# Squared lengths picked in a projection bank, and relative scores as float32 matmuls of 32 rows in four row groups

## The chip, the cores and the metric

The kernel runs on one core of one Trainium2 chip, written engine by engine with semaphores: PE (TensorE), DVE (VectorE), ACT (ScalarE), POOL (GpSimd) and SP (SyncE), the last only issuing DMAs. The metric is the device time of one execution in microseconds. The kernel before took 2570.69 us, the median of three runs (2564.87 to 2573.41).

## The reference

The input has 8 batches of 512 tokens of width 128, all float32. Two layers follow each other, each an attention and an expert part with residual and layer norm.

```python
# layer 0, attention: 16 heads of 64, inverse squared distances as weights
P = X @ W_in + b_in                                # Q, K, V, G of each head
W = (1e-4 + cdist(Q, K)) ** -2;  W = W / (1e-4 + W.sum(-1))
H = G * (W @ V);  x = layernorm(X + H @ W_out + b_out)   # cdist: sqrt(|q|^2 + |k|^2 - 2 q.k)
# layer 0, experts: each of 48 takes its top 128 tokens; gelu between two matmuls; scatter-add
# layer 1, attention: 16 heads of 8, relative positions
q, k, v = xn @ Wq + bq, xn @ Wk + bk, xn @ Wv + bv;  p = pe @ Wp
content = (q + u_bias) @ k.T;  pos = relative_shift((q + v_bias) @ p.T)
attn = softmax((content + pos) * 8 ** -0.5);  out = (attn @ v) @ Wo + bo
# layer 1, experts: a gate over 8, two of them computed: silu(x @ w0.T + b0), silu(x @ w1.T + b1)
```

## The kernel before

**First layer, attention** (`dist_*`). The work is cut into 32 units, four heads of one batch each (`u`, `NG` = 4 units a batch). In unit u PE computes the distances of unit u in four steps (`distances`, L290 with six bf16 rows of squared lengths, L295 with 64 rows of float32), the gates of u-1, the squared lengths of u+1 (`square_rows`, L262), queries and keys of u+2 (L249), values (L276), applies the weights of u-1 (`apply_pair`, L312) and sums them (`sum_weights`, L324); after a batch's last unit it projects out (L334). DVE clamps distances (`clamp`, L420) and reads the banks; ACT takes logarithms (L570), squares for u+2 (L554, L555), then four sigmoids (L575) between two table loads, and at the start of its unit inverts the sums of u-2 (`invert`, L581, L583); POOL squares the weights (L640) and adds halves (L645). Squared lengths are split into three bf16 parts: a high part on ACT (`rows_high`, L561), the rest on DVE (`rows_rest`, L426), a middle part on ACT (L565), and the combined rows on DVE (`rows_parts`, L432), which SP sends by DMA to the rows that L290 reads.

The uses of PSUM banks for projections are listed in order (`dist_prj_uses`), and `dist_banks` gives each a bank: two in turn, save for those in `SHARED_BANKS` (L138). There `rows` has the bank `sums`, in which also the second half of the values and the weights' sums stand, and `square_rows` waits, beside that bank's last reader, for `sums_logged` of u-2 (L257), which ACT gives in `invert`.

**Experts** (`experts_*`): 48 in order, with weights loaded seven ahead by SP, rows gathered and added back by POOL's indirect DMAs. After the eighth, each engine runs a side job for the next layer (`beside_*`): PE turns bias rows into columns and computes the position projection (L1169); it is split into bf16 parts (`split_*`), which SP writes to DRAM and loads as `c_PR`.

**Second layer, attention** (`rel_*`). One step per head, 16 heads a batch, 128 heads (`WORK`); all engines walk through the same steps, and a head is at several stages at once: positions in step w, scores in step w + `LEAD` (4), transposes one step later, `apply` and `fold` one more. Position scores go from PSUM to `c_U` (ACT, L1494), to DRAM (ACT's queue, L1500) and come back shifted as `c_SK` (SP, L1283, `fetch`); DVE adds them to the content scores and takes the maximum (L1667), subtracts it (L1674, POOL for the first quarter, L1317), PE transposes (L1409), ACT takes the exponential (L1507), PE applies it (`apply`, L1420, four column groups) and folds (L1428).

The two score matmuls (L1390, L1397) work on stacks: heads have 8 rows, and to reach float32's precision each is laid out as 48 rows of bf16 parts (`STACK`), two heads in one 128-row operand. ACT and DVE split q + u, q + v and k into high, middle and low parts (`split_high`, `split_left`, `split_middle`, `split_low`), SP writes 18 parts a batch to DRAM (`stack_parts`, L1109) and loads twice six stacks (`load_stacks`, L1275), the first half at step 14 of the batch before, the second at step 4.

`rel_plan` gives the order of the side work of a batch: `begin` pieces (sum of the experts' four accumulators, norm, q, k, parts, v) one per step in the first half of steps 0 to 10 of the batch before, `finish` pieces (heads, output, norm, feed-forward, mix, norm, store) one per step in the second half, from the step after a batch's last `apply`. All small PSUM results share one bank (`j_ps`) in the order `J`.

Of the kernel before, what the change touches and what calls it, by code (L numbers as in the profile page):

```python
# [13 lines left out]
P = 128  # L14
# [123 lines left out]
SHARED_BANKS = {("rows",): "sums", ("values", 0): "values", ("values", 1): "sums"}  # L138

def dist_banks():
# [3 lines left out]
    for use in PRJ:  # L145
        name = SHARED_BANKS.get(use[:1] if use[0] == "rows" else (use[0], use[-1]))
# [77 lines left out]
def dist_pe(e, k, d):  # L224
# [160 lines left out]
def dist_dve(e, k, d):  # L385
# [122 lines left out]
    for u in range(UNITS + 3):  # L508
# [4 lines left out]
        if before:  # L513
            keep_gate(u - 1, 0)
            keep_gate(u - 1, 1)
        if after:
            rows_rest(u + 1)
        if now:
            clamp(u, 1)
        if u + 2 < UNITS and (u + 2) % NG == 0:  # L520
            keep_x((u + 2) // NG)
        if after:
            rows_parts(u + 1)
        if before:
            gate(u - 1, 0)
# [21 lines left out]
def dist_act(e, k, d):  # L547
# [115 lines left out]
NB = 8  # L663
# [187 lines left out]
def experts_sp(e, k, x, beside):  # L851
    for i in range(EX + 2):
        if i + NB - 1 < EX:
            expert_weights(e, k, x, i + NB - 1)
        if i == NB:
            beside(e)
# [74 lines left out]
def experts_act(e, k, x, beside):  # L931
    for i in range(EX + 2):
# [12 lines left out]
        if i == NB:  # L945
            beside(e)
# [42 lines left out]
HB = H1 // 2  # L989
STACK = 6 * DH  # L990
SCALE = float(DH) ** -0.5
WORK = B * H1
LEAD = 4
NU, NK = 2, 4
NE = 8
SPLITS = ((0, 0, 0, 1, 1, 2), (0, 0, 0, 1, 1, 2), (0, 1, 2, 0, 1, 0))

def rel_plan():

    begin = ("sum", "sum_dev", "x2", "dev", "xn", "xnt", "q", "k", "mid", "v", "send")
# [16 lines left out]
    uses = [("cols",), ("p",)] + first  # L1019
# [5 lines left out]
    banked = ("cols", "p", "xnt", "q", "k", "v", "heads", "out", "x3t", "f0", "f1", "f2", "f3", "fold")  # L1025
# [826 lines left out]
```

## Time and profile before

| | us |
|---|---|
| runs, median of 3 | 2570.69 |
| profiled execution, its own time | 2584.37 |
| span, first to last instruction | 2582.6 |
| first attention, 0 to 1154: PE busy | 986.7 |
| experts, 1290 to 1442: POOL busy | 122.4 |
| second attention, 1493 to 2583: PE, DVE busy | 854.9, 794.3 |

In the timeline an instruction's idle time before it stands in brackets, with what ended it; "issue" means that the trace shows no data that came at that moment.

### The profile page before, as it was taken

The page shows a single profiled execution, that of the slowest core. Times are in us where ns is not written, and L with a number is a line of the kernel's source. Part 1 is how long each engine was busy: PE and PEld are TensorE (multiplying, and loading weights), DVE is VectorE, ACT ScalarE, POOL GpSimd, SP SyncE. Part 2 cuts the span into 40 slices and gives each one's busy share as a digit, 9 for nine tenths or more (in the row PEclk, how much of TensorE's full clock was granted, in tenths as well). Part 3 has the DMA queues.
Part 4 walks back from the last instruction along what each step waited for, and adds up shares of the span by engine and source line. Part 5 has one row for each costly group of instructions (what it writes and reads, how often), then busy time and mean ns, then how long its engine had stood idle before and what let it go on. Part 6 is the DMA issues. An engine that isn't in the chain of part 4 may idle for free. (4 is left out here: it accounts for less than half of the span.)

```text
span 2582.6 us, 31882 instructions
## 1 busy us (share of the span) xinstructions
PE 1965.5 (76%) x10891; PEld 989.4 (38%) x10891; DVE 1632.4 (63%) x3614; ACT 1440.6 (56%) x1707; POOL 1167.9 (45%) x705
## 2 busy tenths in 40 slices
PE   6889898989899898951076257878887877878885
PEld 2234232323233242320055124544545454535453
DVE  4556655556656665628932245868686877777775
ACT  4766666767766666620043145656565656556662
POOL 1777777777777777752088211212121212111220
PEclk9899898989999898975588668989898898989997
DMA  4201001010101010112087399998999898989991
GB/s 96 76 18 31 19 19 30 18 30 14 27 19 31 18 27 18 26 34 49 0 174 140 68 290 326 300 328 274 321 289 319 286 317 298 302 276 313 283 307 45
DMA packets 217227, 377.93 MB, mean 146 GB/s; under 512 B 55622, under 2 KB 153708, under 8 KB 200684
## 3 DMA queue, kind: packets, MB, share of 16 engines
q1 hardware_dynamic: 171756, 235.11, 32.6%
q10 hardware_dynamic: 36864, 134.50, 14.5%
q0 software_dynamic: 8448, 6.30, 1.8%
q8 instruction: 88, 1.44, 0.2%
q14 instruction: 71, 0.58, 0.1%
HBM read 187.60 MB, written 169.87 MB: 138 GB/s over the span
## 5 line engine op out<-in xcount | busy, mean ns | idle before, releaser
L640 POOL TENSOR_TENSOR a_S<-a_S 128x1024 f32<-128x1024 f32 x256 | 476.9, 1894 | 322.1 <-ACT a_S L575 322.1
L1317 POOL TENSOR_SCALAR x<-x,c_MX 128x512 f32<-128x512 f32 x128 | 200.1, 1563 | 882.0 <-DVE c_MX L1667 882.0
L420 DVE TENSOR_SCALAR a_S<-ps 128x1024 f32<-128x1024 f32 x256 | 301.6, 1220 | 213.1 <-PE ps L295 213.1
L1667 DVE CUSTOM_DVE_ANT_0 x<-ps,c_SK 128x512 f32<-128x512 f32 x512 | 333.2, 686 | 141.8 <-DMA c_SK<-shift_dram 69.4
L1507 ACT ACTIVATE c_EX<-ps,eps_cols 128x1024 f32<-128x1024 f32 x256 | 284.6, 1112 | 239.7 <-PE ps L1409 189.1
L1494 ACT ACTIVATE c_U<-ps 128x512 f32<-128x512 f32 x512 | 279.4, 595 | 182.3 <-PE ps L1390 135.8
L1409 PE MATMUL ps<-ident,x 128*128 128x128 f32 x2048 | 293.9, 291 | 80.7 <-issue 39.3
L570 ACT ACTIVATE a_S<-a_S,eps_cols 128x2048 f32<-128x2048 f32 x128 | 249.3, 1995 | 128.0 <-DVE a_S L420 128.0
L1409 PEld LDWEIGHTS ps<-ident,x 128*128 128x128 f32 x2048 | 255.8, 151 | 149.0 <-issue 94.5
L645 POOL TENSOR_TENSOR a_W<-a_S 128x1024 f32<-128x1024 f32 x128 | 312.5, 2472 | 0.0
L295 PE MATMUL ps<-a_QP,a_KP 64*128 64x512 f32 x1024 | 288.6, 687 | 0.0
L1390 PE MATMUL ps<-c_PR,c_QV 128*128 128x512 bf16 x512 | 209.5, 411 | 86.4 <-DMA c_KR<-stack_dram 71.0
L312 PE MATMUL ps<-a_S,a_V 128*64 128x512 f32 x1024 | 239.5, 609 | 10.2 <-POOL a_S L640 9.4
L575 ACT ACTIVATE a_S<-a_S,a_ln_eps 128x2048 f32<-128x2048 f32 x128 | 245.8, 1990 | 0.4
L1397 PE MATMUL ps<-c_KR,c_QU 128*128 128x512 bf16 x512 | 205.7, 404 | 37.8 <-DVE c_MX L1667 37.8
L249 PE MATMUL ps<-a_XT,a_W_in 128*128 128x512 f32 x384 | 192.3, 624 | 4.4 <-DVE a_XT L393 2.5
L1674 DVE TENSOR_SCALAR x<-x,c_MX 128x512 f32<-128x512 f32 x384 | 162.7, 480 | 1.6
L1390 PEld LDWEIGHTS ps<-c_PR,c_QV 128*128 128x128 bf16 x512 | 61.0, 119 | 246.7 <-issue 110.2
L1420 PE MATMUL ps<-c_EX,c_V 128*32 128x512 f32 x1024 | 153.5, 675 | 0.3 <-ACT c_EX L1507 0.3
L1681 DVE COPY c_OT<-ps 128x512 f32<-128x512 f32 x128 | 88.0, 688 | 95.2 <-PE ps L1420 95.2
L1428 PE MATMUL ps<-c_fold,c_OT 128*128 128x9 f32 x1024 | 131.6, 256 | 17.4 <-DVE f_PRE L1610 6.7
L295 PEld LDWEIGHTS ps<-a_QP,a_KP 64*128 64x128 f32 x1024 | 100.8, 213 | 108.1 <-issue 108.1
(236 smaller groups left out, 2608.4 us busy)
## 6 DMA issues: line engine op xcount, KB each, us to landing
shift_dram<-c_U ACTq DMA_DIRECT2D x256, 513.0 KB, 8.0
c_SK<-shift_dram SPq DMA_DIRECT2D x128, 1024.0 KB, 9.1
stack_dram<-c_PART SPq DMA_DIRECT2D x150, 128.0 KB
a_RR<-a_RC SPq DMA_DIRECT2D x256, 64.0 KB, 2.0
e_W<-in_L_ffn_W SPq DMA_DIRECT2D x48, 256.0 KB, 3.5
j_A<-acc_dram SPq DMA_DIRECT2D x32, 256.0 KB, 12.5
acc_dram<-zeros SPq DMA_DIRECT2D x24, 256.0 KB, 3.5
c_QV<-stack_dram SPq DMA_DIRECT2D x32, 192.0 KB, 12.3
```

Of the source, the lines that this page charges most:

```text
L295: t = e.matmul(score_ps[odd][:, j, :], d.KP[halves[odd], s, pr, sl * P:(sl + 1) * P], d.QP[halves[odd], s, pr, :], start=False, stop=True)
L312: t = e.matmul(values[halves[odd], :], d.V[:, s, n, h, :], d.S[:, s, h, n, :], start=n == 0, stop=n == NT - 1)
L420: e.tensor_scalar(d.S[:, s, 2 * pr + odd, 2 * half:2 * half + 2, :], score_ps[odd][:, :, :], TINY, None, ALU.max).then_inc(d.clamped, 1)
L570: e.activation(flat, flat, ACT.Ln, bias=zero).then_inc(d.logged, 1)
L575: e.activation(flat, flat, ACT.Sigmoid, scale=-0.5, bias=d.ln_eps[:, 0:1]).then_inc(d.sigmoids_made, 1)
L640: e.tensor_tensor(w, w, w, ALU.mult).then_inc(d.squared, 1)
L645: e.tensor_tensor(d.W2[:, h, :, :], d.S[:, s, h, 0:2, :], d.S[:, s, h, 2:4, :], ALU.add).then_inc(d.added, 1)
L1390: e.matmul(c.u_ps[n % 2], c.QV[:, cl % 2, g, n * P:(n + 1) * P], c.PR[:, h // 2, :], start=True, stop=True).then_inc(c.u_made, 1)
L1409: t = e.transpose(c.t_ps[:, j, n * P:(n + 1) * P], c.TS[:, w % 2, n, jb * P:(jb + 1) * P], k.ident[:, :])
L1494: e.activation(c.U[:, i, n, 1:T + 1], c.u_ps[n % 2], ACT.Copy).then_inc(c.u_kept, 1)
L1507: e.activation(c.EX[:, w % 2, 2 * half:2 * half + 2, :], c.t_ps[:, :, :], ACT.Exp, scale=SCALE, bias=zero).then_inc(c.exps_made, 1)
L1667: e.tensor_tensor_reduce(c.TS[:, s, n, :], c.c_ps[n % 2], c.SK[:, w % NK, n, :], 1.0, -3.0e38, ALU.add, ALU.max, c.MX[:, s, n:n + 1]).then ...
```

## The change

In the first layer the squared lengths use a projection bank in turn, without the wait for `sums_logged`; the second gate of a unit takes the bank `values`. DVE clamps step 1 ahead of `rows_rest` and gates ahead of `rows_parts`; ACT takes `rows_high` ahead of `invert`.

In the second layer stacks, parts and their DRAM buffers go. q and k are projected twice, with `Wq` and `Wk` and with copies of them whose column halves are exchanged, so that each group of four heads stands in two different groups of 32 rows. k (and p) is multiplied by four masks, each of which keeps one head in each group of 32 rows; a score is then one float32 matmul of 32 rows. Quarters n = 0 and 2 use copy 0, 1 and 3 copy 1, and successive steps take heads from successive row groups (`head_of`, `rows_of`). `LEAD` is 5.

```diff
-SHARED_BANKS = {("rows",): "sums", ("values", 0): "values", ("values", 1): "sums"}
+SHARED_BANKS = {("gate", 1): "values", ("values", 0): "values", ("values", 1): "sums"}
...
     def project(use, part):
+        if part == 3 and pr == 1 and u:
+            e.wait_ge(d.gated, 2 * u)
...
     def square_rows(u):
         bank = bank_of(("rows", u))
-        if u >= 3:
-            e.wait_ge(d.sums_logged, u - 2)
         e.wait_ge(d.squared_in, 4 * (u + 1))
...
     def apply_pair(u, pr):
         if pr == 0:
             e.wait_ge(d.prj_read, PRJ["values", u, 1] + 1)
+            e.wait_ge(d.prj_read, PRJ["gate", u, 1] + 1)
... (DVE)
+        if now:
+            clamp(u, 1)
         if after:
             rows_rest(u + 1)
-        if now:
-            clamp(u, 1)
         if u + 2 < UNITS and (u + 2) % NG == 0:
             keep_x((u + 2) // NG)
+        if before:
+            gate(u - 1, 0)
         if after:
             rows_parts(u + 1)
-        if before:
-            gate(u - 1, 0)
... (ACT)
+        if after:
+            rows_high(u + 1)
         if 2 <= u < UNITS + 2:
             invert(u - 2)
-        if after:
-            rows_high(u + 1)
...
-LEAD = 4
+LEAD = 5
+def head_of(w):
+    b, at = divmod(w, H1)
+    return b, NR * (at % NR) + at // NR
+def rows_of(w, copy):
+    g = (w % NR + 2 * copy) % NR
+    return slice(RQ * g, RQ * g + RQ), (w % H1) // NR
...
-    begin = ("sum", "sum_dev", "x2", "dev", "xn", "xnt", "q", "k", "mid", "v", "send")
+    begin = ("sum", "sum_dev", "x2", "dev", "xn", "xnt", "q0", "q1", "k0", "k1", "v")
... (experts' side job, DVE; PE projects p twice)
-    split_left(e, c, 2, 5, 0, ("p",)).then_inc(c.j_read, 1)
-    split_low(e, c, 2, 0)
+    for copy in range(2):
+        e.wait_ge(c.j_made, J["p", copy] + 1)
+        for r in range(NR):
+            t = e.tensor_scalar(c.PM[:, copy, r, :], c.j_ps, c.mask[:, r:r + 1], None, ALU.mult)
+        t.then_inc(c.j_read, 1)
... (PE)
     def positions(w, n):
-        e.matmul(c.u_ps[n % 2], c.QV[:, cl % 2, g, n * P:(n + 1) * P], c.PR[:, h // 2, :], start=True, stop=True
-                 ).then_inc(c.u_made, 1)
+        b, copy, use = w // H1, n % 2, 4 * w + n
+        rows, r = rows_of(w, copy)
+        e.matmul(c.u_ps[n % 2], c.QV[rows, b % 2, copy, n * P:(n + 1) * P], c.PM[rows, copy, r, :],
+                 start=True, stop=True).then_inc(c.u_made, 1)
     def scores(w, n):
-        e.matmul(c.c_ps[n % 2], c.QU[:, cl % 2, g, n * P:(n + 1) * P], c.KR[:, cl % 2, g // 2, :],
-                 start=True, stop=True).then_inc(c.s_made, 1)
+        e.matmul(c.c_ps[n % 2], c.QU[rows, b % 2, copy, n * P:(n + 1) * P], c.KM[rows, b % 2, copy, r, :],
+                 start=True, stop=True).then_inc(c.s_made, 1)
... (DVE; the splits of q and k on ACT and DVE go)
+        if name in ("q0", "q1"):
+            e.tensor_scalar(as_tiles(c.QU[:, b % 2, copy, :]), in_tiles(c.j_ps), c.cols[:, at:at + 1], None, ALU.add)
+            e.tensor_scalar(as_tiles(c.QV[:, b % 2, copy, :]), in_tiles(c.j_ps), c.cols[:, at + 1:at + 2], None, ALU.add
+                            ).then_inc(c.j_read, 1)
+        if name in ("k0", "k1"):
+            for r in range(NR):
+                t = e.tensor_scalar(c.KM[:, b % 2, copy, r, :], c.j_ps, c.cols[:, at:at + 1], c.mask[:, r:r + 1],
+                                    ALU.add, ALU.mult)
+            t.then_inc(c.j_read, 1)
... (SP; the 18 writes and 12 loads a batch go, with their waits)
-def stack_parts(e, k, c, n):
-    def load_stacks(cl):
```

## Rows read from the trace of the kernel before

**Rows 1.** Windows by stage: us, busy us of each engine, clock, DMA share, GB/s

```profile
0.00:1154.00 1154.00, 986.71 (x4513) 381.23 (x4513) 662.29 (x825) 748.77 (x593) 806.34 (x435) 0.92 0.12 30
...
1290.00:1442.00 152.00, 102.37 (x883) 75.14 (x883) 45.30 (x161) 59.00 (x198) 122.41 (x96) 0.87 0.72 138
...
1493.00:2583.00 1090.00, 854.92 (x5424) 521.69 (x5424) 794.25 (x2493) 625.70 (x902) 213.37 (x160) 0.89 0.90 287
```

**Rows 2.** Waits, 0 to 1154: us in total, times, longest

```profile
PE ps L262 <- issue: 113.1, 22, 5.1
```

**Rows 3.** Timeline of one unit, from 461.77: start, us, engine, line

```profile
461.77 0.40 PE L290 MATMUL ps<-a_QR,a_KR 6*128 6x512 bf16 x4
462.10 1.99 PE L295 MATMUL ps<-a_QP,a_KP 64*128 64x512 f32 x8
...
470.36 0.69 ACT L581 ACTIVATE a_RC<-ps,eps_cols 128x512 f32<-128x512 f32 x1
...
471.14 1.93 PE L262 MATMUL ps<-a_SQ,a_pick 128*32 128x512 f32 x8 [5.14 <-issue]
...
473.55 3.32 PE L295 MATMUL ps<-a_QP,a_KP 64*128 64x512 f32 x8
```

**Rows 4.** Windows of three successive units (PE, PEld, DVE, ACT, POOL)

```profile
154.50:188.60 34.10, 28.95 (x128) 9.96 (x124) 19.71 (x22) 23.18 (x19) 24.64 (x12) 0.90 0.07 17
188.60:230.10 41.50, 36.36 (x193) 17.22 (x191) 19.71 (x22) 30.57 (x23) 31.97 (x20) 0.92 0.06 14
230.10:257.10 27.00, 27.00 (x129) 9.83 (x128) 22.84 (x36) 16.33 (x17) 18.96 (x9) 1.00 0.14 39
```

**Rows 5.** Timeline, in the unit from 230.1 and after it

```profile
247.73 0.72 ACT L554 ACTIVATE a_SQ<-a_QP,eps_cols 128x512 f32<-128x512 f32 x1 [4.97 <-DVE a_KP L404]
...
258.82 1.89 POOL L640 TENSOR_TENSOR a_S<-a_S 128x1024 f32<-128x1024 f32 x1 [9.77 <-ACT a_S L575]
```

**Rows 6.** Waits, 1493 to 2583

```profile
PE ps L1390 <- DMA c_KR<-stack_dram: 71.0, 8, 21.3
DVE x L1667 <- DMA c_SK<-shift_dram: 69.4, 17, 7.7
```

**Rows 7.** Windows: a batch; a quiet step; two steps at a batch's change; a full step

```profile
1870.60:2003.00 132.40, 106.44 (x681) 65.75 (x682) 100.53 (x316) 78.85 (x114) 26.67 (x20) 0.90 0.97 306
1956.00:1962.30 6.30, 6.06 (x44) 3.92 (x44) 5.18 (x17) 4.37 (x6) 1.56 (x1) 1.00 1.05 364
1975.00:2003.00 28.00, 15.97 (x86) 10.56 (x86) 10.85 (x35) 8.79 (x12) 3.13 (x2) 0.74 1.04 335
2034.70:2045.60 10.90, 7.17 (x42) 4.07 (x42) 9.60 (x35) 4.28 (x9) 1.56 (x1) 0.84 1.03 293
```

**Rows 8.** Timeline of PE in the quiet step (first of four score matmuls)

```profile
1955.99 0.38 PE L1390 MATMUL ps<-c_PR,c_QV 128*128 128x512 bf16 x1
...
1956.85 1.04 PE L1409 MATMUL ps<-ident,x 128*128 128x128 f32 x8
1957.82 1.06 PE L1420 MATMUL ps<-c_EX,c_V 128*32 128x512 f32 x8
1958.82 0.39 PE L1390 MATMUL ps<-c_PR,c_QV 128*128 128x512 bf16 x1
```

**Rows 9.** Groups by line, whole span: busy us, mean ns, idle before

```profile
L411 DVE TENSOR_SCALAR a_GT<-ps,a_b_cols 128x512 f32<-128x512 f32 x64 | 44.9, 742 | 2.2 <-PE ps L249 2.1
L1218 DVE SCALAR_TENSOR_TENSOR c_RES<-ps,c_cols,c_PART 128x512 f32<-128x512 f32 x25 | 18.0, 747 | 26.1 <-ACT c_PART L1209 19.4 <-PE ps L1352 6.7
```

**Rows 10.** Timeline of the second layer's start

```profile
1461.20 2.07 PE L1352 MATMUL ps<-j_A,c_Wq 128*128 128x512 f32 x2 [1.27 <-DVE j_A L1560]
...
1470.33 11.49 SPq L1109 DMA_DIRECT2D stack_dram<-c_PART  x18
...
1493.11 1.03 PE L1390 MATMUL ps<-c_PR,c_QV 128*128 128x512 bf16 x2 [21.27 <-DMA c_KR<-stack_dram]
```

**Rows 11.** DMA issues: count, KB each, median us to landing

```profile
stack_dram<-c_PART SPq DMA_DIRECT2D x150, 128.0 KB
```

More of the change, by code:

```diff
@@ L145, in dist_banks @@
     for use in PRJ:
-        name = SHARED_BANKS.get(use[:1] if use[0] == "rows" else (use[0], use[-1]))
+        name = SHARED_BANKS.get((use[0], use[-1]))
         if name is None:
@@ L928, in experts_pe, with experts_act @@
             beside(e)
-def experts_act(e, k, x, beside):
+def experts_act(e, k, x):
     for i in range(EX + 2):
@@ L1054, in rel_first_buffers @@
     c.t_made, c.pv_made = sem("c_t_made"), sem("c_pv_made")
-    c.hi_made = [sem(f"c_hi_made{n}") for n in range(3)]
-    c.mid_made = [sem(f"c_mid_made{n}") for n in range(3)]
     c.u_kept, c.exps_made = sem("c_u_kept"), sem("c_exps_made")
@@ L1103, in row_of @@
     return ap.rearrange("(a e) -> a e", a=1)
-def stack_parts(e, k, c, n):
-    to = k.stack_dram[n].rearrange("(h j e) t -> j h e t", j=6, e=DH)
-    for j, part in enumerate(SPLITS[n]):
-        e.dma_start(to[j], c.PART[:, n, part, :]).then_inc(c.parts_moved, 16)
 def rel_first_sp(e, k, c):
@@ L1159, in beside_pe @@
     for n, src in enumerate((2, 3, 1, 4, 5)):
-        t = e.matmul(c.j_ps[:, n:n + 1], c.rows[:, src, :], k.ones[0:1, 0:1], start=True, stop=True)
+        e.matmul(c.j_ps[:, n:n + 1], c.rows[:, src, :], k.ones[0:1, 0:1], start=True, stop=True)
+    for n, src in enumerate((2, 3, 1)):
+        for to, at in ((0, D // 2), (D // 2, 0)):
+            t = e.matmul(c.j_ps[to:to + D // 2, 5 + n:6 + n], c.rows[:, src, at:at + D // 2], k.ones[0:1, 0:1],
+                         start=True, stop=True)
     t.then_inc(c.j_made, 1)
@@ L1167, in beside_pe @@
     e.wait_ge(c.loaded, LOADED)
-    e.wait_ge(c.j_read, 1)
-    e.matmul(c.j_ps, c.Wp[:, :], c.peT[:, :], start=True, stop=True).then_inc(c.j_made, 1)
-def beside_act(e, k, c):
-    e.wait_ge(c.j_made, 2)
-    e.wait_ge(c.zero_made, 1)
-    split_high(e, c, 2, 5)
-    split_middle(e, c, 2, ("p",))
+    for copy in range(2):
+        e.wait_ge(c.j_read, J["p", copy])
+        e.matmul(c.j_ps, c.Wp[:, copy, :], c.peT[:, :], start=True, stop=True).then_inc(c.j_made, 1)
 def beside_dve(e, k, c):
@@ L1291, in rel_sp @@
         b = step // H1
-        if step < WORK and step % H1 == LEAD:
-            load_stacks(2 * b + 1)
         if step % H1 == H1 - 4 and b + 2 < B:
@@ L1297, in rel_sp @@
             piece(p)
-        if step % H1 == H1 - 2 and b + 1 < B:
-            load_stacks(2 * b + 2)
         if 0 < step <= WORK:
@@ L1349, in piece @@
             t.then_inc(c.j_made, 1)
-        if name == "q" or name == "k":
+        if name in ("q0", "q1", "k0", "k1"):
             side(p)
-            e.matmul(c.j_ps, (c.Wq if name == "q" else c.Wk)[:, :], c.XNT, start=True, stop=True).then_inc(c.j_made, 1)
+            e.matmul(c.j_ps, (c.Wq if name[0] == "q" else c.Wk)[:, int(name[1]), :], c.XNT, start=True, stop=True
+                     ).then_inc(c.j_made, 1)
         if name == "v":
@@ L1793, in two_layers_kernel @@
         k.shift_dram = [dram(f"shift_dram{j}", (T, T + 1)) for j in range(NK)]
-        k.stack_dram = [dram(f"stack_dram{j}", (H1 * STACK, T), BF16) for j in range(3)]
         k.ident, k.ones, k.eps = sb("ident", [P, P]), sb("ones", [P, P]), sb("eps_cols", [P, 4])
```

166 lines of the change are left out of this document (53 added, 113 removed).

## The prediction, made before the changed kernel ran

> **What bounds the kernel now.** I read the stages first [rows 1]: the first attention layer takes 1154 of the span's 2582.6 us with the DMA engines at 0.12, the experts 152, the second attention layer 1090 with the DMA engines at 0.90. The change touches the two large ones, and each has its own limit.
>
> In the first layer the waits view holds one entry that belongs to no hand-over of data: PE in front of L262, `square_rows`, 22 times, 113.1 us, never more than 5.1 [rows 2]. The timeline of one unit shows what it is [rows 3]: PE has finished the gate projections at 466.0, but L262 starts at 471.14, right after ACT's L581 (470.36, 0.69). Both use the bank `sums`: `square_rows(u+1)` waits for `sums_logged`, and ACT gives that in `invert(u-2)`, behind the four sigmoids of the unit before. The wait costs a second time: L295 takes 3.32 us behind it and 1.99 in the same unit ahead of it, as the granted clock falls. The unit windows give the sum of both [rows 4]: a unit with the wait takes 34.1 us at clock 0.90, one that also projects a batch out 41.5, and the one after it, for which ACT had time to catch up, 27.0 at clock 1.00 with PE never idle. So the trace holds the unit without the wait: 7.1 us shorter.
>
> In the second layer the waits name the stacks [rows 6]: 71.0 us of PE for `c_KR<-stack_dram` in 8 waits, one of them the 21.3 us of the start [rows 10], and 69.4 us of DVE for `c_SK<-shift_dram`, mostly in the same places. The windows of one batch tell the kinds of step apart [rows 7]: the batch takes 132.4 us; a quiet step 6.3, in which PE is busy 6.06; a step full of side work 10.9, in which DVE is busy 9.60; and the two steps at which the next batch's stacks come in 28.0 together, at clock 0.74. In the quiet step PE is one chain [rows 8]: four score matmuls, 0.86 us to the next line, eight transposes, 0.97, apply, 1.00, four scores again.
>
> **The change, part by part, against the profiled execution.** Its span is 2582.6, its own time 2584.4.
>
> *Rows of the first layer.* `square_rows` moves to a projection bank and loses its wait for `sums_logged`; the second gate takes its place in the bank `values`. Of the 22 waits each is worth 34.1 - 27.0 = 7.1 us [rows 2, 4]: 156 us. What is late next? ACT: its sigmoids and table load still end some 8.5 us into a unit (470.3 - 461.8 in [rows 3]); `rows_high` then needs the bank, made long before, then the inversion (now behind it), `rows_middle` and the logarithms follow, about 11 us into the unit. In the unit of 27.0 the squares of the unit after next wait 4.97 us for DVE, until 247.73, 17.6 into the unit [rows 5]; the inversion and two logarithms (2.0 each) fit between 11 and there, so the sigmoids start where they start in that unit. POOL: it began its unit at 258.82, that is 28.7 after PE's unit began at 230.1 [rows 5], and is busy 24.6 [rows 4]; it ends at 53.3, and PE wants its sums at 27.0 + 25.1 = 52.1. So about every second unit is late by 1.2, and after a batch's output (7.4 us of PE) there is room again: some 11 us over the stage. The new waits ride on work done earlier: `gated` is given at the end of the unit before, three us ahead of the second gate projection, and the `values` bank is read by then; DVE stands at `rows_rest` until ACT's copy of the bank, which comes about when its second clamp ends. Sum: 156 - 11 = **145 saved**. Bounds: 165, if POOL never holds; 100, if the DVE order costs 2 us in each unit.
>
> *The side job among the experts.* SP loses 8 stack transfers, which stood ahead of weights; POOL is busy 122.4 of 152 us there, issuing and gathering [rows 1], and it sets the pace through them, so nothing comes back. DVE gets eight multiplications of 128x512 out of PSUM in place of three operations, 8 x 0.74 - 3 x 0.75 = 3.7 us more [rows 9], beside POOL's lead: I take **+2** (0 to 4). The dropped memsets of POOL lie beside the routing: nothing.
>
> *Start of the second layer.* The stack writes (11.49 us of issue from 1470.33), the loads and their landing go, and four projections stand there in place of two. Each takes 2.07 at the low clock, the DVE behind it 1.4 (two operations) or 2.8 (four) [rows 9, 10]. From 1461.2: q 2.07 + 1.4, again 3.5, k 2.07 + 2.8, again 4.9, v 2.1: first scores at about 1479 to 1481 for 1493.1. **13 saved.**
>
> *Stacks within a batch.* 18 writes and 12 loads each batch: in all 150 x 128 KB [rows 11] and, by the code, 96 loads of 48 x 4 rows of 1 KB, together 38 of the stage's 313 MB (287 GB/s over 1090 us, [rows 1]). The two steps of 28.0 us would be 6.3 + 6.0: 15.7 saved [rows 7]. What is left for DMA fits: the share falls from 0.97 by an eighth.
>
> *Float32 scores.* Here the trace shows no such operation: 32 rows, 128 columns of weights, four row groups. Nearest rows: four bf16 matmuls in four row groups take 0.40 together, so four groups run side by side; eight records of L295 (each float32 matmul leaves two records), in two row groups, take 1.99, four rounds [rows 3]; eight of L1420, in four column groups, take 1.06, two rounds, and 1.00 to the next line [rows 8]. So the second record of each matmul also runs beside the others' in either case, and a round costs (1.99 - 1.06) / 2 = 0.46. I take L1420 with 0.1 more for 128 weight columns, 1.1 for 0.86 now, and 0.06 for one more change of shape: 0.27 a half, **0.55 a step**. Bounds: 0 a step (groups of four stay at 0.86), 5.5 a step (all eight records one after another, 8 x 0.46 for 0.86, twice). In the 11 steps of 16 that PE sets it shows, +5.9; beside DVE's steps it is covered.
>
> The Trainium skill, "TensorE: Matmul & The Clock Gate", Part 3, says that matmuls start and end strictly in program order. If the two records of a matmul are neighbours in the program, four matmuls in four groups need five rounds by that rule, and 1.06 us for L1420 speaks against it; the rule stays as a rival below, since each score matmul, unlike L1420's, has its own semaphores. "TensorEngine Tiling (Array Packing)", Key Properties, says that a change of tiling mode drains the engine; the 0.97 in front of L1420, where eight transposes that last 1.04 in all with their tail would let the next line start after 0.88, agrees.
>
> *DVE in a batch.* Four plus eight operations at 0.70 to 0.74 for the twelve reads of q0, q1, k0, k1 (L411 is the like one), less six splits of 0.75 (L1218 and, alike, L1229) [rows 9]: 8.4 - 4.5 = +3.9, and DVE sets those steps (k0 falls together with the output's moments). The hand-over between ACT and DVE in the q step goes, -1.4 (from 0, if PE's wait for the bank stays, to -3). ACT has room.
>
> Batch: 132.4 - 15.7 + 5.9 + 3.9 - 1.4 = 125.1, 7.3 less. Six middle batches 44, the first, with its start-up, 3; the last has no successor, so no stall, only 11 x 0.55 = +6. LEAD 5 for 4 puts one more step into the drain, +4. Stage: -13 - 47 + 6 + 4 = **-50**.
>
> Sum: 2584.4 - 145 + 2 - 50 = 2391. The profiled execution lies 13.7 above the median of the runs shown (2570.7), so timed runs should give **2378 us**, 0.925 of before. Likeliest case's own range: 2340 to 2415.
>
> **Rivals.**
> 1. *The scores' rounds go in order.* Mechanism: the second record of each matmul holds up the next group's first, because every one of them carries its own wait and signal. Five rounds for two: +3 x 0.46 = 1.4 a half, 2.8 a step in place of 0.55. On the 11 PE steps +25 a batch, on the others perhaps half, +6: 8 x 31 = +245 on the sum: 2378 + 245 = 2623, slower than before. It decides from 1.6 us a step on. For it: no row has waits between grouped float32 matmuls. Against it: the third matmul of L290 has a wait of its own (L286) and the four still take 0.40. It is also what the page's strict order gives. 5 in 100.
> 2. *The second layer gives nothing back*: SK fetches, 1 MB each, still come late at a batch's change, since joins and moments stay there, and DVE's k0 step grows to 11: the 50 vanish, 2428. For it: DVE waits 69.4 us on SK. Against: the stacks alone filled the queue there. 17 in 100.
> 3. *The second layer goes to its engines' floor.* DVE is busy 100.5 of the 132.4 in that batch; with 104.4 and good overlap a batch takes 115, another 10 x 7 = 70: 2308. For it: PE's slow clock behind the stalls goes everywhere. Against: the 10.9 steps are DVE's own. 10 in 100.
> 4. *The first layer's wait moves* to POOL or to DVE's new order, and only a third of 145 comes: 2475. 7 in 100. With nothing at all the change would not do what it says there: 2523, 1 in 100.
>
> **How the numbers follow.** Forecast 60, rivals 5, 17, 10, 8. Less than 0.3% (about what a measurement of this kernel can tell from nothing, 8 us) can only come from a mix of rivals 1 and 4. Faster 0.94, same 0.01, slower 0.05. Range for 8 in 10: from rival 3's side, 2315, to past rival 2, 2450.
>
> **What would show it.** First layer: all plain units 27 to 28.2 us at clock 1.00, no wait in front of `square_rows`, ACT or POOL free of new gaps. Second layer: the four score matmuls' eight records within 1.1 to 1.25 us, quiet steps 6.7 to 6.9, no step pair of 28, batches 120 to 129; DMA share about 0.85. The prediction is wrong if quiet steps pass 7.5, if units stay above 30, or if batches still end in waits for SK.

## The result, and the profile of the changed kernel

The changed kernel takes **2454.3 us** (median of 3 runs, 2450.1 to 2456.2) for 2570.7: ratio 0.955, interval 0.9515 to 0.9581. Repeated later in five rounds beside the kernel before it gave 0.9546 (0.9527 to 0.9565). The prediction had 2378 (0.925) and a range of 2315 to 2450. The direction was right, the gain was 116 us for the 193 foretold, and the time lies just outside the range.

Its profiled execution took 2456.2 us (span 2454.4), 128.2 less than the profiled execution before, and 1.9 above its own median where that of before lay 13.7 above: 12 of the 76 us of the miss are this difference, 65 are in the terms. By stage, in us of the two profiled executions:

| stage | before | after | change | predicted |
|---|---|---|---|---|
| first layer | 1154.2 | 1040.4 | -113.8 | -145 |
| routing, experts, start of the second layer | 338.9 | 332.7 | -6.2 | -11 |
| second layer from its first scores on | 1089.5 | 1081.3 | -8.2 | -37 |

The windows by stage, answering to [rows 1]: PE's share rises in both layers (0.86 to 0.91, 0.78 to 0.87), so does the clock (0.92 to 0.97, 0.89 to 0.92). The DMA engines' share falls in the second, from 0.90 to 0.82, and stays near 0.12 in the first.

```profile
0.00:1040.00 1040.00, 944.41 (x4513) 372.40 (x4513) 722.18 (x824) 742.35 (x593) 813.97 (x435) 0.97 0.13 33
1190.00:1335.00 145.00, 99.05 (x857) 71.16 (x855) 45.43 (x153) 53.73 (x185) 113.62 (x87) 0.86 0.68 130
1373.00:2454.00 1081.00, 937.64 (x6478) 530.15 (x6476) 831.73 (x2536) 606.97 (x860) 213.41 (x160) 0.92 0.82 258
```

**First layer.** The waits of PE there, for those of [rows 2]: the 113.1 us in front of `square_rows` are one wait of 2.3. A new one leads the list, PE's sums (L325) for POOL's additions (L646).

```profile
PE ps L325 <- POOL a_W L646: 40.1, 18, 8.2
PE ps L290 <- DVE a_S L421: 18.8, 19, 1.9
...
PE ps L262 <- issue: 2.3, 1, 2.3
```

Four successive units, for those of [rows 4] (first the one that projects a batch out): 36.0, 31.8, 28.0, 26.8, together 122.7, where four took 136.6 before. Only the last of them is the plain unit that the prediction had everywhere.

```profile
538.30:574.33 36.03, 33.92 (x194) 16.62 (x191) 22.59 (x22) 31.51 (x23) 34.42 (x20) 1.00 0.07 17
574.33:606.17 31.84, 29.15 (x130) 10.41 (x130) 26.32 (x36) 15.68 (x16) 16.86 (x9) 0.95 0.15 40
606.17:634.19 28.02, 26.53 (x128) 9.47 (x125) 21.33 (x22) 23.84 (x20) 25.08 (x12) 1.00 0.10 25
634.19:660.95 26.76, 26.55 (x128) 9.50 (x124) 21.60 (x22) 21.73 (x19) 24.64 (x12) 1.00 0.09 22
```

The timeline of the unit of 31.8 shows why. DVE's L433 (`rows_parts`) begins at 586.62, lasts 5.13 us and ends at 591.75, just after POOL's four additions. The third clamp (L421) stands behind it, PE's L290 waits for the clamp, and the distances behind that run at 2.91 for 1.99.

```profile
581.88 9.31 POOL L646 TENSOR_TENSOR a_W<-a_S 128x1024 f32<-128x1024 f32 x4
...
586.62 5.13 DVE L433 SCALAR_TENSOR_TENSOR a_R<-a_part,a_cut,a_res 128x512 bf16<-128x512 bf16 x1
...
592.93 0.39 PE L290 MATMUL ps<-a_QR,a_KR 6*128 6x512 bf16 x2 [1.95 <-DVE a_S L421]
594.07 0.39 PE L290 MATMUL ps<-a_QR,a_KR 6*128 6x512 bf16 x2 [0.74 <-DVE a_S L421]
594.38 2.91 PE L295 MATMUL ps<-a_QP,a_KP 64*128 64x512 f32 x8
```

In the unit with a projection out (here one of an earlier batch) and in the one of 28.0, PE waits for its sums instead (L325):

```profile
319.74 1.92 PE L325 MATMUL ps<-a_W,ones 128*32 128x512 f32 x16 [2.13 <-POOL a_W L646]
...
632.33 1.92 PE L325 MATMUL ps<-a_W,ones 128*32 128x512 f32 x16 [1.49 <-POOL a_W L646]
```

**Second layer.** No wait for a stack is left, and none of DVE for SK. PE in the quiet step, for [rows 8]: the score matmuls leave eight records in two rounds, 1.14 us in all, 1.07 to the next line; the step takes 7.1.

```profile
2231.12 0.69 PE L1331 MATMUL ps<-c_PM,c_QV 32*128 32x512 f32 x1
2231.13 0.69 PE L1341 MATMUL ps<-c_KM,c_QU 32*128 32x512 f32 x1
...
2231.67 0.59 PE L1341 MATMUL ps<-c_KM,c_QU 32*128 32x512 f32 x1
2232.19 1.09 PE L1353 MATMUL ps<-ident,x 128*128 128x128 f32 x8
2233.21 1.07 PE L1364 MATMUL ps<-c_EX,c_V 128*32 128x512 f32 x8
```

Windows of a batch and of its longest step, for [rows 7]: the batch takes 132.6 (before 132.4) although the two steps of 28.0 are now 14.2; at offset 5 (the step's number in its batch, from 0) stands a long step, 12.9 in the mean, here at clock 0.72, in which PE waits 4.1 us behind DVE's mixing of the output.

```profile
1859.90:1992.50 132.60, 115.57 (x814) 65.47 (x813) 105.63 (x323) 76.04 (x108) 26.67 (x20) 0.92 0.83 267
...
2163.00:2175.00 12.00, 7.89 (x51) 4.52 (x43) 9.08 (x29) 3.69 (x7) 1.56 (x1) 0.72 0.55 167
```

### The profile page after: what moved, and what is told of

The parts are those of the page before. It is cut to its first block, busy times and chain, and to the rows that moved or that the text cites. A ratio compares the mean times of both kernels' runs of the same rounds, so it can differ in the third digit from the quotient of the medians.

```text
span 2454.4 us, 33803 instructions
## 1 busy us (share of the span) xinstructions
PE 2014.8 (82%) x11961; PEld 992.8 (40%) x11961; DVE 1738.3 (71%) x3669; ACT 1410.7 (57%) x1657; POOL 1154.8 (47%) x701
## 4 chain that ended last, share of the span: by engine, by line
PE 40%; DVE 23%; POOL 17%; issue 8%; ACT 7%; DMA 3%; SPq 1%; ACTq 0%; DVEq 0%; POOLq 0%
POOL a_S L641 9%; PE ps L1331 7%; POOL a_W L646 6%; PE ps L295 5%; DVE x L1609 5%; PE ps L1353 5%; PE ps L1364 4%; PE ps L251 3%; PE ps L1372 3%; PE ps L313 3%; DVE x L1616 3%; PE ps L335 3%; ACT a_S L571 2%; DVE c_KM L1511 2%; DMA shift_dram<-c_U 2%
## 5 line engine op out<-in xcount | busy, mean ns | idle before, releaser
L641 POOL TENSOR_TENSOR a_S<-a_S 128x1024 f32<-128x1024 f32 x256 | 486.1, 1930 | 200.0 <-ACT a_S L576 200.0
L421 DVE TENSOR_SCALAR a_S<-ps 128x1024 f32<-128x1024 f32 x256 | 301.3, 1218 | 172.1 <-PE ps L295 171.6
L1353 PEld LDWEIGHTS ps<-ident,x 128*128 128x128 f32 x2048 | 242.4, 148 | 198.8 <-issue 170.0
L1331 PE MATMUL ps<-c_PM,c_QV 32*128 32x512 f32 x1024 | 313.5, 672 | 7.0 <-ACT c_U L1426 7.0
L646 POOL TENSOR_TENSOR a_W<-a_S 128x1024 f32<-128x1024 f32 x128 | 307.4, 2433 | 0.0
L1341 PE MATMUL ps<-c_KM,c_QU 32*128 32x512 f32 x1024 | 305.6, 657 | 0.0
L295 PE MATMUL ps<-a_QP,a_KP 64*128 64x512 f32 x1024 | 264.0, 635 | 0.0
L1372 PE MATMUL ps<-c_fold,c_OT 128*128 128x9 f32 x1024 | 129.7, 254 | 32.8 <-DVE f_PRE L1552 11.5
L1331 PEld LDWEIGHTS ps<-c_PM,c_QV 32*128 32x128 f32 x1024 | 88.6, 192 | 142.0 <-issue 76.6
L1372 PEld LDWEIGHTS ps<-c_fold,c_OT 128*128 128x128 f32 x1024 | 126.6, 194 | 46.9 <-issue 34.0
```

The costliest lines, as they stand in the source:

```text
L295: t = e.matmul(score_ps[odd][:, j, :], d.KP[halves[odd], s, pr, sl * P:(sl + 1) * P], d.QP[halves[odd], s, pr, :], start=False, stop=True)
L421: e.tensor_scalar(d.S[:, s, 2 * pr + odd, 2 * half:2 * half + 2, :], score_ps[odd][:, :, :], TINY, None, ALU.max).then_inc(d.clamped, 1)
L641: e.tensor_tensor(w, w, w, ALU.mult).then_inc(d.squared, 1)
L646: e.tensor_tensor(d.W2[:, h, :, :], d.S[:, s, h, 0:2, :], d.S[:, s, h, 2:4, :], ALU.add).then_inc(d.added, 1)
L1331: e.matmul(c.u_ps[n % 2], c.QV[rows, b % 2, copy, n * P:(n + 1) * P], c.PM[rows, copy, r, :], start=True, stop=True).then_inc(c.u_made, 1)
L1341: e.matmul(c.c_ps[n % 2], c.QU[rows, b % 2, copy, n * P:(n + 1) * P], c.KM[rows, b % 2, copy, r, :], start=True, stop=True).then_inc(c.s_m ...
```

## The experiments

Ratios are to the kernel before on the same chip, whose median there was 2576 to 2582 us. Two lengths are read from each profiled execution: the end of the first layer (1040.4 in the changed kernel, 1047.5 in its repetition) and the second layer from its first scores on (1081.3 and 1078.8). "Batch" is the mean of batches 2 to 6 (131.5 before, 130.8 after).

**The two parts.** e1 applies only the parts of the diff up to line 610 to the kernel before, e2 only the rest.

> Only the first layer's part of the change (rows in a projection bank, the second gate in the bank of the values, the new orders of DVE and ACT); the second layer is the one before, with its stacks. If the two parts add up: the first layer ends at about 1040 us as in the changed kernel, the rest lasts as long as before (1428), the timed run is 2570.7 - 114 = 2457 us. Rival: the second layer's side job and stacks move with the earlier start and the rest differs by more than 5 us either way.

> Only the second layer's part (float32 scores in four row groups, no stacks, LEAD 5); the first layer is the one before. If the parts add up: first layer 1154 us, experts 4 us longer, start of the second layer 13 us shorter, batches 8 us shorter in all: about 2570.7 - 14 to 17 = 2555 us, ratio 0.994. The prediction had 2570.7 - 48 = 2523 for this part.

e1: 0.9551 (0.9517 to 0.9585), first layer 1039.8, second 1088.9. e2: 0.9949 (0.9927 to 0.9971), first 1153.8, second 1079.3. Stage by stage, in single executions, the parts add up: nearly the whole gain is the first layer's, and by e2's ratio 13 us are the rest's. The ratios of e1 and of the whole change (0.9551, and 0.9548 and 0.9546) don't tell this small second part from nothing.

**DVE's order.** e3:

```
-        if after:
-            rows_parts(u + 1)
         if now:
             clamp(u, 2)
+        if after:
+            rows_parts(u + 1)
```

> The changed kernel with DVE's rows_parts behind its third clamp in place of ahead of it. Theory: DVE's L433 (two operands in SBUF, 0.75 us alone) can't start while POOL adds; in one unit of four it waits 4.4 us until POOL's last addition ends, and the third clamp, PE's distances and the clock wait behind it. Behind the clamp nothing waits for it: the 31.8 us units fall to 27 to 28.5, the first layer ends 20 to 33 us earlier than 1040, timed run 2421 to 2434 us. Rival (POOL's pace alone sets the units, its additions end too late for PE's sums): the four units still take about 122.7 and the run stays at 2454 +- 4. Third: rows then come too late for the next unit's distances, and units get longer.

0.9542 (0.9512 to 0.9572), first layer 1043.6: no gain that these runs can tell. The unit of 31.8 did fall to 27.1, and the 5.1 us of L433 to 0.7 there; but the others rose, 38.7, 27.1, 30.0, 27.8. So the hold on L433 is real and removing it alone brings nothing, as PE's wait moves to the sums and to the output's unit. The theory was half right: a second limit stands right behind.

**POOL's output bias on PE.** e4:

```
+            e.matmul(bank[:, n * P:(n + 1) * P], k.ones[0:1, :], d.bo[0:1, :], start=True, stop=False)
...
-                t = e.tensor_tensor(Y, Y, d.bo[:, :], ALU.add)
```

> The changed kernel with the output bias of the first layer added by PE (four one-row matmuls into the bank of the output) in place of POOL's four additions, 7.4 us of POOL a batch. Both theories expect a gain: with the lock, POOL's additions end before DVE asks for L433, 31.8 us units become 27 to 28, first layer 20 to 33 us shorter; with POOL's pace, the waits of PE in front of its sums (1.5 us in a 28.0 unit) go too, 1 to 2 us more in each unit behind an output. PE pays 0.5 to 1 us a batch. Timed run 2420 to 2435 us. If neither holds: 2454 + 0 to 8.

0.955 (0.952 to 0.958), first layer 1050.5. The unit of 31.8 became 27.1 to 27.4; the unit with the output took 38.3 to 43.1 in six of seven batches. Each one-row matmul costs 0.41 us to the next line, 1.6 a batch, and the mean granted clock in that stretch differs from batch to batch behind the same gap of 2.1 us (windows of the output in two batches, each with its gap):

```profile
312.00:331.00 19.00, 16.87 (x94) 13.03 (x92) 3.75 (x4) 10.71 (x7) 17.52 (x10) 0.73 0.00 1
437.50:451.30 13.80, 11.68 (x90) 9.12 (x89) 3.37 (x3) 10.56 (x7) 12.31 (x7) 1.00 0.00 1
```

PE's gap in front of its sums, 2.1 us, was untouched: these additions of the bias lie where POOL has time, and were not part of the limit.

**The chain itself.** In the plain units after, four times stand at nearly the same distance from the start, whatever the unit's length: the sigmoids 26.1, POOL's first square 28.1, its last addition's end 52.8 to 53.2, PE's sums 52.9 to 53.4. In a unit of 31.8 all four come 4 to 5 us later. e5 takes one addition out of it:

```
-        e.wait_ge(d.added, G * (u + 1))
+        e.wait_ge(d.added, (G - 1) * (u + 1))
+        e.wait_ge(d.squared, 8 * (u + 1))
-        for n in range(2):
-            for h in range(G):
+        for n in range(NT):
+            for h in range(G) if n < 2 else (G - 1,):
+                w = d.W2[:, h, n, :] if h < G - 1 else d.S[:, u % 2, h, n, :]
```

> The changed kernel in which PE sums one head of four from its squares directly (four tiles in place of the two that POOL adds first): POOL makes three additions a unit, not four, PE 16 + 4 records. Theory: the units are held by a chain over two of them: from a unit's start 26.1 us to its sigmoids, 2 to the first squares, 25.1 of POOL, and PE's sums start 0.15 behind POOL's last addition. One addition (2.4 us) less: the gap of 2.1 us in front of PE's sums in output units and of 1.8 in the unit after the next goes, DVE's L433 waits 2.4 less in the unit of 31.8. Four units take 122.7 - 2.1 - 1.8 - 2.3 + 4 x 0.5 = 118.5, the first layer ends near 1010 us, ratio to before 0.943. Rival: only PE's work counts: 4 x 0.5 more a cycle, the first layer ends at 1055, ratio 0.961.

> The same with DVE's rows_parts behind the third clamp. Theory: with the chain 2.4 us shorter the gain of the order, given back before in the later units, is kept: no unit at 31, four units take about 26.9 + 27.5 + 27.5 + 34.5 = 116.5, first layer ends at 995 us, ratio 0.937. Rival: the order gives back again, four units as without it.

(e6 adds e3's edit.) e5: 0.9535 (0.9498 to 0.9572), units 35.5, 29.5, 28.2, 28.2: the gaps of 2.1 and 1.8 us are gone, as the chain has it, but the plain unit rose by 1.7, not 0.5, as the four added matmuls use one column group each and go one after another (4 x 0.43). e6: 0.9507 (0.9471 to 0.9544), 35.7, 28.8, 28.3, 28.2. The chain is shown, its cure was mispriced. Without that price (4 x 1.7 of a cycle of 121.4) a cycle of e5 would be 114.6, so by this estimate most of the loss goes with POOL's share of the chain, even in DVE's old order.

e11 shortens it without PE, and has e3's edit:

```
+            flat = d.S[:, u % 2, G - 1, :, :].rearrange("p n t -> p (n t)")
+            e.wait_ge(d.sigmoids_made, 4 * u + G)
+            e.activation(flat, flat, ACT.Square, bias=zero).then_inc(d.act_squared, 1)
...
                         h = 2 * pr + odd
+                        if h == G - 1:
+                            continue
```

> The changed kernel's first layer with ACT squaring the fourth head in one operation of 2 us (POOL makes 6 of its 8 squares) and DVE's rows_parts behind the third clamp. Theory (chain of two units through sigmoids, POOL and PE's sums): POOL 3.8 us shorter, sums ready 49.4 us after the unit's start where PE gets to them at 51 to 52, PE pays nothing: units of 26.5, 27.1, 26.5 and 34, 114 to 115 for 122.7, first layer ends at 980 us, run 2454 - 60 = 2394 us, ratio 0.931. Rival: ACT's 2 us more put off its rows and logarithms, and units stay at 28 and above: 120 a cycle, first layer 1020, ratio 0.947.

**0.9407 (0.9386 to 0.9428)**, first layer 1008.4, units 35.3, 27.1, 27.0, 28.0 = 117.4. This is near the prediction's cycle (116.8), in part by luck: POOL does 3.8 us less here than the prediction had, and the units of 28.0 have a limit that it did not name. With POOL's work shortened and L433 behind the clamp, 32 us come back. ACT's square in DVE's old order was not run, so the two shares are not told apart. What is left is the first of these rows: PE waits for POOL's first squares, 0.9 us in a unit of 28.0.

```profile
PE ps L316 <- POOL a_S L649: 21.6, 20, 4.1
...
PE ps L252 <- DVE a_QP L404: 9.1, 24, 1.0
```

**Moving pieces in the second layer.** e7 puts a pause ahead of `xn`; e8 sets LEAD to 4 and orders the heads so that a step's matmuls stay in four row groups.

```
-    begin = ("sum", "sum_dev", "x2", "dev", "xn",
+    begin = ("sum", "sum_dev", "x2", "dev", "pause", "xn",
```
```
-LEAD = 5
+LEAD = 4
+def place(at):
+    return (at // 4) % 2 + 2 * (at % 2), 2 * (at // 8) + (at % 4) // 2
```

> The changed kernel with an empty piece ahead of the normalisation of the next batch's input, so that it falls half a step pair behind the mixing of the output in place of beside it. Theory: the step at offset 5 (12.9 us in place of 6.8) is PE's transposes of xn waiting behind DVE's mix (4.1 us), with PE idle 4.1 us and at the low clock after; apart, the steps at offsets 4 to 6 (27.4 us) take 22 to 23, a batch 126, the run 30 us less than 2454, ratio 0.943. Rival: DVE's work of those steps sets the time however it lies, batch 130 to 131, ratio 0.955.

> The changed kernel with LEAD 4 and the heads in an order that keeps the four score matmuls of a step in four row groups (with the order of the change they would fall in two). Output pieces come one step earlier, mix beside dev, not beside xn. Theory: offsets 0 to 7 take 65.2 + 0.4 x 8 = 68 in place of 70.2, and the drain is a step shorter: batch 128.5, run 15 + 7 us less, ratio 0.946. Rival: at LEAD 4 the shifted positions come late (DVE waits for them as before the change) and the time stays or grows, ratio 0.955 to 0.965.

e7: 0.9557 (0.9519 to 0.9595), batch 130.5: the rival held. Offset 5 fell to 12.0, offset 3 rose to 11.5 and offset 11 to 10.2. e8: 0.9489 (0.945 to 0.9528), second layer 1078.6, batch 131.6, with the long steps at offsets 2, 4 and 10. The coincidence of mix and xn was not the cause; the same DVE work makes long steps wherever it lies.

**What the float32 scores cost.** e9 keeps the operands in bf16, e10 reads the first copy only, so that four matmuls share two row groups.

```
-    c.KM, c.PM = sb("c_KM", [P, 2, 2, NR, T]), sb("c_PM", [P, 2, NR, T])
+    c.KM, c.PM = sb("c_KM", [P, 2, 2, NR, T], BF16), sb("c_PM", [P, 2, NR, T], BF16)
```
```
-        b, copy, use = w // H1, n % 2, 4 * w + n
+        b, copy, use = w // H1, 0, 4 * w + n
```

> The changed kernel with the four score operands kept in bf16 (one part in place of three, so the scores lose precision): one record a matmul in place of two, everything else as it is. The four float32 matmuls take 1.07 us to the next line; four bf16 ones of L290 take 0.33. Theory A (the scores' time stands in every step, DVE's steps too, since DVE waits for the scores and PE for DVE): 16 x 2 x 0.74 = 24 less a batch, batches 2 to 6 at 107, run 2454 - 180. Theory B (as predicted: it shows only in the 11 steps that PE sets): 16 less a batch, batches at 115, run 2454 - 125. The plain step (offsets 12 to 15) goes from 7.1 to 5.7 by either.

> The changed kernel with every score matmul reading the first copy: positions of a step lie in one row group, scores in the next, so four matmuls share two row groups; both copies are still made. A group's two matmuls then go one after another: four rounds, 2 x 0.46 us more a half. By theory A 16 x 1.84 = 29 us more a batch (160), run 2454 + 225; by theory B 20 more a batch, run 2454 + 160. If the rounds go in order anyway (rival 1 of the prediction) nothing changes: 2454.

e9: 0.9434 (0.9405 to 0.9463), batch 125.5. e10: 1.0102 (1.0048 to 1.0156), batch 144.5, slower than the kernel before. Both theories were wrong in size: a batch of e9 fell by 5.3 for 16 to 24, one of e10 rose by 13.7 for 20 to 29. The timeline of e10 shows four rounds, 1.92 to the next line for 1.07:

```profile
2299.91 0.69 PE L1331 MATMUL ps<-c_PM,c_QV 32*128 32x512 f32 x1
...
2300.45 0.59 PE L1331 MATMUL ps<-c_PM,c_QV 32*128 32x512 f32 x1
...
2300.88 0.59 PE L1331 MATMUL ps<-c_PM,c_QV 32*128 32x512 f32 x1
...
2301.31 0.59 PE L1331 MATMUL ps<-c_PM,c_QV 32*128 32x512 f32 x1
...
2301.83 1.16 PE L1298 MATMUL ps<-c_Wv,j_A 128*128 128x128 f32 x8
```

Windows of one batch each, e9 then e10:

```profile
1847.60:1974.10 126.50, 96.14 (x685) 60.62 (x684) 104.56 (x322) 75.77 (x109) 26.73 (x20) 0.88 0.90 280
```
```profile
1917.50:2059.60 142.10, 137.10 (x815) 75.40 (x814) 108.11 (x323) 79.58 (x109) 26.68 (x20) 0.96 0.77 247
```

PE's time in a batch, busy and idle by the records (means): after 113.7 + 17.1, e9 96.9 + 28.6, e10 139.5 + 5.0. Some 17 us less of PE work turned into 11.5 more of idle time at a lower clock, 26 more used up 12 of it: a third of the one shows and half of the other. PE's busy time alone does not bound the batch; that PE's and DVE's chains alternate by step was read, not tested. In e9 another wait shows, which the expectation did not have: ACT waits for its own writes of the position scores, 80.0 us in the layer (window 1375 to 2418) for 17.7 in the changed kernel.

```profile
ACT c_U L1426 <- DMA shift_dram<-c_U: 80.0, 41, 5.0
```

**Second copies, stacks, and both prices together.** The three kernels leave out work that the result needs, from the second or third batch on. The first edit is e12's, the second e13's; e14 is e9 with e12's.

```
+            if copy and b >= 2:
+                e.tensor_scalar(c.KM[:, b % 2, copy, 0, 0:DH], c.j_ps[:, 0:DH], c.cols[:, at:at + 1], c.mask[:, 0:1],
```
```
-            stack_parts(e, k, c, 0)
+            stack_parts(e, k, c, 0, 1 if b else H1)
...
+                if cl > 1:
+                    dst, v = dst[0:DH, 0:1, :], v[0:DH, 0:1, :]
```

> The changed kernel in which the second copies of queries and keys are not made from batch 2 on (8 of 512 columns, so the scores of these are stale): PE has 2 x 1.0 us less a batch, DVE 2 x 0.7 + 4 x 0.7 - 0.3 = 3.9 less. Theory: both stand in the batch, 5 us less (125.8), run 2454 - 30. Rival: DVE's share lies beside PE's other work, 2 us less a batch, run 2454 - 12.

> The kernel before, with one head of sixteen in each stack write and one row block of eight rows in each stack load from the second batch on (the scores then use stale stacks): the same 30 transfers a batch, some 6 per cent of their bytes. Theory A (the stall of the two steps at a batch's change, 26.2 us together against 12.6, is the stacks'): batches 2 to 6 take 118 for 131.5, the second layer is some 80 to 90 us shorter, run at 0.967 of before. Theory B (the fetches of the shifted positions stay late with or without stacks, or the number of transfers counts and not their bytes): 125 to 131, ratio 0.98 to 1.0.

> The changed kernel with bf16 score operands and without the second copies from batch 2 on (leaves out two parts of the float32 operands, and the copies are stale). If the two prices add: 130.8 - 5.3 - 1.0 = 124.5 a batch. If the second copies are hidden beside PE's float32 work alone, they show here in full: 125.5 - 3.9 = 121.6. Ratio 0.935 to 0.94.

e12: 0.9523 (0.9501 to 0.9545), batch 129.8, second layer 1071.0: the rival, 1 us a batch. e13: 0.9684 (0.9661 to 0.9708), batch 121.7, **second layer 1006.5 for 1089.5**: the stacks' bytes cost the kernel before 83 us there. The steps at offsets 14 and 15 took 6.4 and 9.3, not 6.3 and 6.0. The 30 transfers a batch are still made, and at offset 15 of the batch below DVE waits 3.7 for SK, so the price of the stacks as a whole may be higher. e14: 0.9371 (0.9342 to 0.9401), batch 125.1. Beside e9 that is 0.4 a batch by one execution of each, but 0.006 by the runs, some 16 us with about 11 either way: whether the two prices add stays open.

A batch of e13, and its waits for SK from 1500 to 2400:

```profile
1950.90:2074.10 123.20, 105.43 (x680) 65.22 (x681) 100.71 (x316) 78.77 (x115) 26.68 (x20) 0.92 0.92 291
...
DVE x L1671 <- DMA c_SK<-shift_dram: 10.1, 4, 3.7
```

**Combinations.** e15: e11 with ACT's square ahead of the second row part, and the two copies of transposed rows on ACT. e16: the same square, e8's second layer. e17: e16 with the square behind ACT's first two logarithms. e18: the changed kernel again. The first edit below is e17's place of the square, the second e15's copies.

```
+            if pr == 0 and 0 < u <= UNITS:
+                flat = d.S[:, (u - 1) % 2, G - 1, :, :].rearrange("p n t -> p (n t)")
+                e.wait_ge(d.sigmoids_made, 4 * u)
+                e.activation(flat, flat, ACT.Square, bias=zero).then_inc(d.act_squared, 1)
```
```
+            e.activation(to, c.j_ps, ACT.Copy).then_inc(c.j_read, 1)
```

> The changed kernel with rows_parts behind the third clamp, ACT squaring the fourth head in its idle time between the inversion and the second row part of the next unit, and in the second layer the two copies of transposed rows (heads, x3t) on ACT in place of DVE. First layer, theory: the row parts and logarithms are no longer put off, sigmoids start at 26.1 to 26.6, POOL's first squares no longer hold up PE's values (0.9 us a unit), cycle of 4 units 114.5 to 115.5 for 117.4, first layer ends at 990 to 995. Second layer: DVE 1.4 us less a batch where PE waits for DVE (offsets 7 and 11): 1 to 3 us a batch. Run 2454 - 47 - 15 = 2392 us, ratio 0.931. Rival: ACT's copies delay its exponentials and the second layer gets longer.

> The same first layer as the run before it; the second layer with LEAD 4 and the heads in the order that keeps four row groups, copies on DVE. First layer as there, 990 to 995. Second layer 1078 us, 0 to 5 less than the changed kernel's 1081. Run 2454 - 47 - 3 = 2404 us, ratio 0.935.

> As the last combination (LEAD 4, four row groups, rows_parts behind the third clamp), with ACT's square of the fourth head behind the first two logarithms of the next unit, where ACT waited 2 us for DVE's keys. Theory: sigmoids start at 26.1 us of a unit as in the changed kernel, POOL is 5.4 us shorter than it was, PE never waits: units of 26.5, 27.1, 26.5 and 34.0, 114.1 a cycle, the first layer ends at 985, second layer 1073 to 1078; ratio 0.928 to 0.932. Rival: the row parts still put the logarithms off, cycle 117, ratio 0.938.

> The changed kernel once more, for comparison on the same chip: ratio 0.952 to 0.958.

e15: 0.9455 (0.9437 to 0.9472), batch 133.5: the rival, ACT's copies cost 2.7 a batch. e16: 0.938 (0.9364 to 0.9396), first layer 1006.8, second 1073.1. **e17: 0.9375 (0.936 to 0.939), 2415.6 us**, beside e18 at 0.9546 and 2461.1 us: 46 us faster than the changed kernel and 162 faster than the one before. In e16 and e17 the first layer's cycle stayed at 117.4 with units of 28.0, wherever ACT's square lay, so the expectations of 114 to 115.5 failed. The rows of e17 suggest a loop over a single unit: sigmoids at 28.6, first square 30.6, the four squares of the first pair done at 38.2, which is 10.2 into the next unit, where the second half of PE's L316 starts; and from there to the next sigmoids 18.4. 9.6 + 18.4 = 28.0. This was read, not tested.

## Why the prediction was right and wrong

**The reading of the waits was right.** `square_rows` lost its wait, e1 shows nearly the whole gain in that layer, and plain units of 26.5 to 26.8 at clock 1.00 exist.

**First layer, -145 foretold, -114 measured: what is late next was mis-sized.** Of a cycle of four the prediction had 116.8 (three of 27.0, one of 34.4, 1.4 for POOL); the trace has 122.7. Without gaps the units sum to 114.1, a little under the forecast. On top come 3.9 us of PE waiting for POOL's sums, where the prediction had 1.4, and 4.7 for DVE's L433, where it had nothing (its lower bound named the DVE order, but not this cause). In five of six cycles L433 was held 5.1 us: 5 x 5.9 = 30 of the 31 us missing. In the sixth it was held 1.4, and that cycle took 116.3. Two terms of the sum failed: the 11 us for POOL (1.4 a cycle, measured 3.9), and DVE's new order at nothing. The ground for the second, "DVE stands at `rows_rest` until ACT's copy of the bank", followed DVE's semaphores and took its durations as fixed. The limits stand behind each other: e3 removes DVE's alone and gains nothing, e11 eases both and gives 32 us, and e5's estimate gives POOL's the greater part.

Before the change the same operation took 2.0 us in the median for 0.74 alone; the prediction never read that row. All but two of 32 in either kernel were stretched so, and each began 0.20 us before a POOL instruction's end, within 5 ns (start reckoned back from its end by the 0.75 it takes alone). In 25 of the 30 after the change, and in all 30 before it (29 of them between two additions), this was the first such end, with POOL's next instruction right behind; that one then took 0.45 longer (squares 2.34 for 1.89, additions 2.8 for 2.37). Only the five of 5.1 us missed an end between two additions and stood until POOL's last. Why, no run shows. The Trainium skill, "SBUF — State Buffer", section "Who interferes with whom", says that a DVE instruction with two SBUF inputs contends with a GpSimd instruction that reads SBUF, and that the later one waits. By that rule L433 and L459 are held and L427, which reads one of its operands from PSUM, is not; the trace agrees (0.74 in all 32).

**Experts, +2 foretold.** The routing up to the first gather took 1.8 us more, and from there to the last gather 4.8 more. e2, which has the second part alone, shows such a loss too (3.1 and 2.9). The cause stays open. **Start, -13 foretold:** 12.5 from PE's first transposes to the first scores.

**Second layer, -37 foretold, -8 measured: the stacks' stall was mis-sized.** The step that failed is "The two steps of 28.0 us would be 6.3 + 6.0: 15.7 saved". Seven such changes of batch are 110 us; e13 takes the stacks' bytes away and wins 83. The 28.0 was one batch's pair where the mean is 26.2, and in e13 the pair still takes 15.7. With e13 as the measure that is 27 of the 29 us missing, and everything else, foretold at +73, came to 1081.3 - 1006.5 = +75. e13 keeps the transfers, so this split is not exact. Counted by steps it is another: the seven pairs lost 81 us (183.5 to 102.1) where the prediction had 7 x (15.7 - 1.1 for the scores) = 102, which is 21 of the 29, and all other steps together cost 73 where it had 65.

Inside that sum the sizes were less good. The group of four scores was priced well (1.07 us for 1.13; a round more costs (1.92 - 1.07) / 2 = 0.42 for 0.46), though the terms as written, 1.1 for 0.86 and 0.06, give 0.30 a half and not 0.27. Relative to the kernel before that is 0.21 a half. Rival 1, rounds in order, is refuted: five rounds would be 2.1. The Trainium skill, "TensorE: Matmul & The Clock Gate", Part 3, has matmuls start and end in program order; if the records of one matmul are neighbours in the program, it does not hold for them here, as four first records run together before the four second ones. "In the 11 steps that PE sets it shows; beside DVE's steps it is covered" failed as a picture: e9 and e10 show a third of PE's work less, and half of PE's work more, in the batch. The quiet step went from 6.3 to 7.1, not 6.85: 0.42 from the scores, 0.10 from the output's matmul, 0.17 more of waiting for DVE, the rest in the lines behind. Two projections more on PE, 2 us a batch, were left out of the prediction; "DVE, +3.9" was 5.2 in busy time and the two together 1.0 in a batch (e12). LEAD 5 for 4, with its order of heads and pieces, cost 0 to 8 us (second layer 1078.6 in e8 and 1073.1 in e16, beside 1081.3 and 1078.8). Of the 75 us, e12 gives the second copies 8 to 10. e9's 38 (second layer 1043.0) is not the scores' part of it: it takes 0.70 a half away where the change added 0.21, by which share, an estimate, 11 are the scores'. So more than half of the 75 has no experiment to its name and stays open.

**The end, by rivals.** Rival 2 (nothing back in the second layer, 2428) described its stage by size, not by cause: no SK wait is left. Rival 4 (the wait moves to POOL or DVE's order) named the first layer's cause, with a third kept; 78 per cent was kept.

## What to carry to other kernels

When a wait of PE is taken out, follow the whole loop to its next iteration, through every engine, in distances from the unit's start; and test near limits one by one and together before calling either worthless: e3 alone was nil, and how much of e11's 32 us is its share was not run. Before reordering DVE beside a busy POOL, compare each operation's longest with its shortest duration: a spread at one shape is waiting that no wait view shows. Price a stall from the mean of all its instances and from what the same steps would still take without its cause.

## What the runs showed of the hardware that was not expected

- A DVE operation with two operands in SBUF mostly got in at the first end of a POOL instruction, between two that follow each other at once, and POOL's next then took 0.45 us longer. But one begun at 586.62 while POOL added was not let in when that addition ended, near 588.87, only when POOL's last ended at 591.19; five of 30 went so. The cost in the first layer of the changed kernel is 42 us for L433 and 60 for L459 beyond their shortest durations; for L459 the waits of PE show 9.3.
- Four float32 matmuls of 32 rows take two rounds in four row groups (1.07 us to the next line) and four in two (1.92).
- The DMA share in the second layer fell only from 0.90 to 0.87 in the kernel before without its stacks' bytes (31 MB of 378 in the whole run), and the time fell by 83 us of 1090: the share did not tell what the stacks cost.
- After the same idle gap of 2.1 us PE ran one batch's output at clock 1.00, that is 2.4 GHz throughout, and another's at a mean of 0.73, in windows of 13.8 and 19 us.
